# One core, a decoder layer: TensorE multiplies the identity ahead of the waiting steps of the first attention

## The chip, the core and the metric

The kernel runs on one core of a Trainium2 chip. The metric is the device time of one execution in microseconds, median of several. The times name the engines as the profile does: PE (TensorE matmuls), PEld (TensorE weight loads), DVE (VectorE), ACT (ScalarE), POOL (GpSimd) and SP (SyncE, which issues most transfers).

## The reference, cut to what is computed

64 sequences of 128 tokens and 128 features pass through three post-norm blocks. All arithmetic is in fp32.

```python
x = layernorm(x + linear(local_attn(x) + dilated_attn(x), Wo, bo))   # 16 heads of 8, chunks of 16 tokens,
                                                                     # once on neighbours, once on every third token
q, k, v = x @ Wxq + bxq, ctx @ Wxk + bxk, ctx @ Wxv + bxv            # ctx: 77 tokens of 96 features
x = layernorm(x + softmax(q @ k.T / sqrt(128)) @ v)
g, u = einsum('bsh,ehf->ebsf', x, w_gate), einsum('bsh,ehf->ebsf', x, w_up)   # e = 8 experts, f = 512
e_out = einsum('ebsf,efh->ebsh', silu(g) * u, w_down)
x = layernorm(x + einsum('ebsh,bse->bsh', e_out, cw))                # cw: normalised product of two softmaxes over e
```

## The kernel before, in words

The 64 sequences are 16 groups of T = 4. For each group there is an attention part (self-attention, cross-attention, the routing weights; `run_att(g)`) and a feed-forward part (`run_ffn(f, ...)`, 32 chunks: 8 experts times 4 slices of 128). Five engines each walk the same table of 32 steps with three places each; the table `AT` says at which step and place each engine does which piece of attention. `walk(engine, run_ffn, run_att)` interleaves the feed-forward of one group with the attention of the next. The code is written out without loops on the engines, so every instruction of every group is its own.

Only the first attention, `walk("PE", None, run_att(0, first=True))`, has no feed-forward beside it. In its place the engines prepare the expert weights: 24 pieces of 128x512 are loaded by SP into `sh`, split by ACT (L774) into a high part `wH` and by POOL (L1086) into a low part `wL`. After it TensorE waits for all 24 (`piece_lo`) and begins the first feed-forward with L598, L599 and L600 (three matmuls of 128x512 for each product, high and low parts).

TensorE's steps of the first attention, in their order, and the lines that the profile shows for them:

- `xt` (L460, L462) transposes of the inputs; `qk` (L470, L471) and `vn` (L501) projections; `sc_last` and `sc` 0 to 3 (L441) scores. `sc` 1, 2 and 3 are the three steps with b above 0; each waits for POOL's spread queries `qo` (L1044).
- `av` (L532): eight steps (p, phase, h) of 64 or 72 small matmuls each, attention weights times values. The first one waits for the transfers of the values into `Vst`, which SP issues (L363, L368, L372), and for the transposed weights.
- `kv` (L541, L543): keys and values of the cross-attention. `wo` (L550): output projection of the self-attention; it waits for ACT and DVE, which add the two halves of `av`.
- `x1t` (L450): transposes of the first layer norm's result, which waits for DVE, POOL and ACT (L671). `qx` (L562), `sx` (L568), `pt` (L450), `ax` (L580): the cross-attention, each waiting for a copy or softmax step of ACT or DVE.
- `x2t` (L450): transposes of the second layer norm's result, again behind DVE, POOL and ACT. `rt` (L591): router logits. Then the wait for `piece_lo` and for the high and low parts of the result, `x2H` and `x2L`.

In PSUM, `pair[0]` and `pair[1]` serve attention; the three banks `ring` and the bank `y_ps` serve the feed-forward. Neither `ring[2]` nor `y_ps` is written or read in the first attention; the first feed-forward product that uses `ring[2]` is the gate of its second chunk.

Of the kernel before, what the change touches and what calls it, by code (L numbers as in the profile page):

```python
# [34 lines left out]
P = 128  # L35
# [8 lines left out]
T = 4  # L44
# [94 lines left out]
def build_decoder(nc, x, ctx, cst, WqT, WkT, WvT, WoT, bq, bk, bv, bo, Wxq, Wxk, Wxv, bxq, bxk, bxv,  # L139
                  w_router, w_gating, w_gate, w_up, w_down, out):  # L140
    B, L, D = x.shape
    _, LC, DC = ctx.shape
    E, _, F = w_gate.shape
# [9 lines left out]
    with ExitStack() as stack:  # L153
# [21 lines left out]
        ident = cs[:, C_ID:C_ID + P]  # L175
# [251 lines left out]
        def _(pe):  # L427
# [6 lines left out]
            nc_pe.matmul(bias_ps[:, P:2 * P], ones, rows[:, P:2 * P], start=True, stop=True).then_inc(pe_bias, 1)  # L434
            pe.wait_ge(bias_ready, 1)

            def run_att(g, first=False):
                def scores(bank, b, j, q):

# [13 lines left out]
                def step(name, args):  # L453
# [17 lines left out]
                        nc_pe.matmul(t[:, 1, :], wkT[:, :], src, start=True, stop=True).then_inc(pair_done[PAIR["qk"]], 1)  # L471
                    elif name == "sc":
                        b, = args
                        pe.wait_ge(qbd_ready, T * g + b + 1)
                        if b == 0:
                            pe.wait_ge(vS_ready, g + 1)
# [12 lines left out]
                    elif name == "sc_last":  # L489
                        pe.wait_ge(qlast_ready, g + 1)  # L490
                        pe.wait_ge(k_ready, g + 1)
                        pe.wait_ge(pad_ready, g + 1)
                        pe.wait_ge(q_ready, g + 1)
                        bank = pair[PAIR["sc_last"]][:, 0, 0:T * NQ * CHUNK].rearrange("p (b c) -> p b c", b=T)
                        for b in range(T):
                            ins = scores(bank[:, b, :], b, NBLK - 1, [Qbd_last[:, WIN * b + s] for s in range(WIN)])
                        ins.then_inc(pair_done[PAIR["sc_last"]], 1)
                    elif name == "vn":
                        t = pair[PAIR["vn"]]
                        for b in range(T):  # L500
                            ins = nc_pe.matmul(t[:, 0, b * P:(b + 1) * P], xT[:, b, 0:P],  # L501
                                               wvT[:, :],
                                               start=True, stop=True)
                        ins.then_inc(pair_done[PAIR["vn"]], 1)
                    elif name == "av":

                        p, phase, h = args
                        t = pair[PAIR["av"]]
                        if phase == 0 and h == 0:
                            pe.wait_ge(pt_ready, 2 * g + p + 1)  # L510
                        if h == 0 and (p or phase):
                            pe.wait_ge(av_done, 7 * g + 4 * p + 2 * phase)
                        if p == 0 and phase == 0 and h == 0:
                            pe.wait_ge(vloc_in, 16 * LOC_DMAS * (g + 1))
                            pe.wait_ge(vatr_in, 16 * ATR_DMAS * (g + 1))
                            pe.wait_ge(s_ready, 3 * g + 2)
                        pe.sem_inc(av_open, 1)
                        b = 2 * p + h
                        local = [(phase, j, BLK * j + CHUNK * phase, 1, CHUNK) for j in range(NLOC)]
                        s = 1 - phase  # L520
                        far = [(s, NLOC + r, r + DIL * CHUNK * s, DIL, CHUNK) for r in range(DIL)]
                        for j, r, half in PARTS:
                            if half == s:
                                far.append((s, j, DIL * BLK + r, DIL, len(atrous_half(r))))
                        for n in range(max(len(local), len(far))):
                            for x in range(QUAD):
                                for bank, blocks in ((0, local), (1, far)):
                                    if n < len(blocks):
                                        s, j, at, step_, k = blocks[n]
                                        rows = slice(CHUNK * QUAD * s, CHUNK * QUAD * (s + 1))  # L530
                                        at += b * P
                                        ins = nc_pe.matmul(  # L532
                                            t[BLK * x:BLK * (x + 1), bank, at:at + step_ * (k - 1) + 1:step_],
                                            Vcol[rows, b, j, x], Pt[rows, b, j, x // 2, x % 2, 0:k],
                                            start=True, stop=True)
                        ins.then_inc(pair_done[PAIR["av"]] if p and phase and h else av_done, 1)
                    elif name == "kv":
                        pe.wait_ge(ctxT_ready, g + 1)
                        pe.wait_ge(s_ready, 3 * g + 3)
                        t = pair[PAIR["kv"]]  # L540
                        nc_pe.matmul(t[:, 0, 0:T * LC], wxk[:, :], ctxT[:, :], start=True, stop=True)  # L541
                        for b in range(T):
                            ins = nc_pe.matmul(t[0:LC, 1, b * P:(b + 1) * P], ctxT[:, b * LC:(b + 1) * LC],  # L543
                                               wxv[:, :], start=True, stop=True)
                        ins.then_inc(pair_done[PAIR["kv"]], 1)
                    elif name == "wo":
                        pe.wait_ge(oT_ready, g + 1)
                        t = pair[PAIR["wo"]]
                        for b in range(T):
                            ins = nc_pe.matmul(t[:, 0, b * P:(b + 1) * P], oT[:, b, 0:P], woT[:, :],  # L550
                                               start=True, stop=True)
                        ins.then_inc(pair_done[PAIR["wo"]], 1)
                    elif name == "x1t":
                        pe.wait_ge(x1_ready, g + 1)
                        pe.wait_ge(kx_ready, g + 1)
                        pe.wait_ge(vx_ready, g + 1)
                        t = pair[PAIR["x1t"]]
                        transposes(t, x1, P).then_inc(pair_done[PAIR["x1t"]], 1)
                    elif name == "qx":
                        pe.wait_ge(x1T_ready, g + 1)  # L560
                        t = pair[PAIR["qx"]]
                        nc_pe.matmul(t[:, 0, :], wxq[:, :], x1T, start=True, stop=True).then_inc(pair_done[PAIR["qx"]], 1)  # L562
                    elif name == "sx":
                        pe.wait_ge(qx_ready, g + 1)
                        pe.wait_ge(kx_ready, g + 1)
                        t = pair[PAIR["sx"]]
                        for b in range(T):
                            ins = nc_pe.matmul(t[:, 0, b * LC:(b + 1) * LC], QxT[:, b, :], KxT[:, b, :],  # L568
                                               start=True, stop=True)
                        ins.then_inc(pair_done[PAIR["sx"]], 1)  # L570
                    elif name == "pt":
                        pe.wait_ge(ex_ready, g + 1)
                        t = pair[PAIR["pt"]]
                        transposes(t, Px, LC).then_inc(pair_done[PAIR["pt"]], 1)
                    elif name == "ax":
                        pe.wait_ge(pxT_ready, g + 1)
                        pe.wait_ge(vx_ready, g + 1)
                        t = pair[PAIR["ax"]]
                        for b in range(T):
                            ins = nc_pe.matmul(t[:, 0, b * P:(b + 1) * P], PxT[:, b, :], Vx[:, b, :],  # L580
                                               start=True, stop=True)
                        ins.then_inc(pair_done[PAIR["ax"]], 1)
                    elif name == "x2t":
                        pe.wait_ge(x2_ready, g + 1)
                        t = pair[PAIR["x2t"]]
                        transposes(t, x2[g % 2], P).then_inc(pair_done[PAIR["x2t"]], 1)
                    elif name == "rt":
                        pe.wait_ge(x2T_ready, g + 1)
                        t = pair[PAIR["rt"]]
                        for b in range(T):  # L590
                            ins = nc_pe.matmul(t[:, 0, b * 2 * E:(b + 1) * 2 * E], x2T[:, b * P:(b + 1) * P],  # L591
                                               wrg[:, :], start=True, stop=True)
                        ins.then_inc(pair_done[PAIR["rt"]], 1)
# [50 lines left out]
                return chunk  # L644

            walk("PE", None, run_att(0, first=True))
            pe.wait_ge(piece_lo, PIECES)
            walk("PE", run_ffn(0, None, 1), run_att(1))
            for i in range(2, G):
# [507 lines left out]
```

## Time and profile before

| | before |
|---|---|
| device time, median of 3 (lowest, highest) | 1597.39 us (1594.48, 1598.89) |
| the profiled execution's own time | 1597.9 us |
| its span, first to last instruction | 1595.9 us |
| PE busy | 1496.0 us (94%) |
| POOL, ACT, DVE busy | 1132.3, 977.1, 860.2 us |
| mean granted clock of TensorE over the span | 0.962 |

The span is 2.0 us shorter than the execution's own time; what is said of stretches is in microseconds from the span's start. A granted clock of 1.00 is 2.4 GHz and one of 0.50 is 1.2 GHz.

### The profile page before, as it was taken

Reading aid. Unit: us, or ns where it says so; the run is one execution under the profiler, and the core shown is the slowest. Engines: PE = TensorE matmul, PEld = TensorE weight load, DVE = VectorE, ACT = ScalarE, POOL = GpSimd, SP = SyncE. Lnnn points to the kernel's source line nnn. Section 1 sums busy time; section 2 is a strip of 40 time slices with the busy share of each in tenths; the row PEclk is TensorE's granted clock in tenths of the full one; section 3 lists DMA queues with packets and bytes.
Section 4 is the critical chain, followed back from the end, with each engine's and each line's share of the span. In section 5 each row is a group of like instructions: output and inputs, shape, how many; then the busy total and the mean of one; then the engine's idle time right before and its main releaser. Section 6 shows DMA issues by size and latency. Waiting matters only on the chain.

```text
span 1595.9 us, 42228 instructions
## 1 busy us (share of the span) xinstructions
PE 1496.0 (94%) x16902; PEld 1215.1 (76%) x16902; DVE 860.2 (54%) x1754; ACT 977.1 (61%) x1732; POOL 1132.3 (71%) x956
## 2 busy tenths in 40 slices
PE   4479999999899999999999999999999999999996
PEld 3357878788788887888778787887878788787875
DVE  3245565645557474565646455564555646455543
ACT  2345757656576665657656575765657566665753
POOL 5555777868578685767858676786867768686776
PEclk8579999999999999999999999999999999999998
DMA  4311121211112121111202112120111212111010
GB/s 107 111 37 35 37 47 34 57 35 43 42 28 57 35 56 29 45 47 28 57 28 53 39 39 41 33 63 29 44 42 37 47 34 58 29 38 44 28 38 22
DMA packets 145334, 69.93 MB, mean 44 GB/s; under 512 B 90866, under 2 KB 126708, under 8 KB 145140
## 3 DMA queue, kind: packets, MB, share of 16 engines
q1 hardware_dynamic: 143904, 66.80, 16.6%
q8 instruction: 135, 2.21, 0.6%
q10 hardware_dynamic: 1236, 0.44, 0.1%
q14 instruction: 59, 0.48, 0.1%
HBM read 55.35 MB, written 11.83 MB: 42 GB/s over the span
## 4 chain that ended last, share of the span: by engine, by line
PE 91%; issue 4%; POOL 2%; DVE 1%; ACT 1%; ACTq 0%; DMA 0%; POOLq 0%; DVEq 0%
PE ring L598 15%; PE ring L599 15%; PE ring L600 15%; PE y_ps L598 8%; PE y_ps L600 7%; PE y_ps L599 7%; PE pair L532 7%; PE pair L441 6%; PE pair L450 1%; PE pair L543 1%; PE pair L550 1%; PE pair L580 1%; PE pair L562 1%; PE pair L568 1%; PE pair L470 1%
## 5 line engine op out<-in xcount | busy, mean ns | idle before, releaser
L1099 POOL TENSOR_TENSOR hL<-sh,hH 128x512 fp32r<-128x512 f32 x512 | 659.0, 1293 | 329.8 <-ACT hH L781 328.9
L996 DVE TENSOR_TENSOR sh<-sh,ring 128x512 f32<-128x512 f32 x512 | 350.4, 685 | 378.4 <-PE ring L600 266.0
L794 ACT ACTIVATE sh<-ring 128x512 f32<-128x512 f32 x512 | 305.9, 598 | 387.9 <-PE ring L600 385.4
L598 PE MATMUL ring<-x2H,wH 128*128 128x512 f32 x1024 | 428.3, 418 | 4.2 <-DVE x2L L946 3.7
L599 PE MATMUL ring<-x2L,wH 128*128 128x512 f32 x1024 | 404.7, 395 | 0.1
L600 PE MATMUL ring<-x2H,wL 128*128 128x512 f32 x1024 | 404.7, 395 | 0.0
L781 ACT CAST hH<-sh 128x512 fp32r<-128x512 f32 x512 | 313.5, 612 | 1.1 <-DVE sh L996 1.1
L598 PEld LDWEIGHTS ring<-x2H,wH 128*128 128x128 f32 x1024 | 195.4, 191 | 48.6 <-issue 9.7
L600 PEld LDWEIGHTS ring<-x2H,wL 128*128 128x128 f32 x1024 | 194.9, 190 | 43.7
L599 PEld LDWEIGHTS ring<-x2L,wH 128*128 128x128 f32 x1024 | 195.8, 191 | 38.7 <-issue 4.7
L598 PE MATMUL y_ps<-hH,wH 128*128 128x512 f32 x512 | 217.3, 424 | 3.3 <-POOL hL L1099 2.1
L600 PE MATMUL y_ps<-hH,wL 128*128 128x512 f32 x512 | 200.9, 392 | 0.0
L599 PE MATMUL y_ps<-hL,wH 128*128 128x512 f32 x512 | 200.6, 392 | 0.0
L532 PEld LDWEIGHTS pair<-late,Vst 64*32 64x32 f32 x8704 | 103.6, 146 | 68.3 <-issue 68.0
L532 PE MATMUL pair<-late,Vst 64*32 64x16 f32 (+2 forms) x8704 | 114.3, 214 | 39.7 <-issue 38.8
L1095 POOL TENSOR_TENSOR ysum<-ysum,yexp 128x512 f32<-128x512 f32 x112 | 144.3, 1288 | 1.9 <-DVE yexp L975 1.9
L598 PEld LDWEIGHTS y_ps<-hH,wH 128*128 128x128 f32 x512 | 96.7, 189 | 33.3 <-issue 10.2
L1044 POOL TENSOR_TENSOR qo<-qv,cs 128x1024 f32<-128x1024 f32 x64 | 120.7, 1897 | 0.0
L600 PEld LDWEIGHTS y_ps<-hH,wL 128*128 128x128 f32 x512 | 96.4, 188 | 21.2
L599 PEld LDWEIGHTS y_ps<-hL,wH 128*128 128x128 f32 x512 | 96.9, 189 | 19.7 <-issue 3.6
L441 PEld LDWEIGHTS pair<-late,qo 128*64 128x64 f32 x2304 | 89.6, 145 | 26.6 <-POOL qo L1044 13.7
L441 PE MATMUL pair<-late,qo 128*64 128x64 f32 x2304 | 99.3, 248 | 9.7 <-POOL qo L1044 7.8
(130 smaller groups left out, 1632.6 us busy)
## 6 DMA issues: line engine op xcount, KB each, us to landing
cwb<-cwd SPq DMA_DIRECT2D x128, 256.0 KB, 3.3
x_in<-in_x SPq DMA_DIRECT2D x16, 256.0 KB, 3.0
v_loc<-vS SPq DMA_DIRECT2D x64, 64.0 KB, 1.8
Vst<-v_loc SPq DMA_DIRECT2D x128, 32.0 KB, 1.9
out<-yo SPq DMA_DIRECT2D x16, 256.0 KB, 3.7
v_atr<-vS SPq DMA_DIRECT2D x48, 64.0 KB, 2.0
Vst<-v_loc SPq DMA_DIRECT2D x192, 8.0 KB, 1.7
Vst<-v_atr SPq DMA_DIRECT2D x128, 24.0 KB, 2.1
```

Of the source, the lines that this page charges most:

```text
L441: ins = nc_pe.matmul(bank[BLK * 2 * s:BLK * 2 * (s + 1)], q[s], keys(Kq[:, :, b, :], j, s), start=True, stop=True)
L450: ins = nc_pe.transpose(t[0:n_out, 0, b * k:(b + 1) * k], s, ident[0:k, 0:k])
L532: ins = nc_pe.matmul(t[BLK * x:BLK * (x + 1), bank, at:at + step_ * (k - 1) + 1:step_], Vcol[rows, b, j, x], Pt[rows, b, j, x // 2, x % 2, ...
L598: nc_pe.matmul(dst, wH[(slice(None), *w)][:, a:a + P], rh, start=start, stop=False)
L599: nc_pe.matmul(dst, wH[(slice(None), *w)][:, a:a + P], rl, start=False, stop=False)
L600: return nc_pe.matmul(dst, wL[(slice(None), *w)][:, a:a + P], rh, start=False, stop=stop)
L781: sc.copy(hH[:, n % 4, :], sh[:, n % 4, :]).then_inc(hH_ready, 1)
L794: sc.activation(sh[:, n % 4, :], ring[2 * (NCH * f + n) % 3][:, :], ACT.Silu).then_inc(silu_ready, 1)
L996: ve.tensor_tensor(sh[:, n % 4, :], sh[:, n % 4, :], ring[(2 * (NCH * f + n) + 1) % 3][:, :], ALU.mult)\
L1044: po.tensor_tensor(Qbd[:, b % 2], Qr[:, b, 0:SBLK].rearrange("p j (s k) -> p (j s) k", s=WIN) .unsqueeze(2).broadcast_to([P, n, QUAD, CHUNK]),
L1095: po.tensor_tensor(ysum[:, :, :], ysum[:, :, :], yexp[:, :, :], ALU.add).then_inc(sum_done, 1)
L1099: po.tensor_tensor(hL[:, n % 4, :], sh[:, n % 4, :], hH[:, n % 4, :].bitcast(F32), ALU.subtract)\
```

## The change

A helper `keep_warm(n)` issues n matmuls whose both operands are the identity: the stationary one is the 128x128 identity, the moving one is the same identity read four times, 512 columns in all. The result goes to `ring[2]`, and nobody reads it. It waits for nothing and signals nothing. It is called in the first attention alone, each time ahead of a step's own waits: once each ahead of `sc` 1, 2 and 3; three times ahead of the first `av` step and once ahead of the three later `av` steps with h = 0; three times ahead of `x1t`; four times ahead of `x2t`; and twice after the walk, ahead of the wait for `piece_lo`. That is 3 + 6 + 3 + 4 + 2 = 18 products.

```diff
+            def keep_warm(n):
+
+                for _ in range(n):
+                    nc_pe.matmul(ring[2][:, :], ident, ident.unsqueeze(1).broadcast_to([P, T, P]), start=True, stop=True)
+
...
                     elif name == "sc":
                         b, = args
+                        if first and b:
+                            keep_warm(1)
                         pe.wait_ge(qbd_ready, T * g + b + 1)
...
                         p, phase, h = args
+                        if first and h == 0:
+                            keep_warm(1 if p or phase else 3)
                         t = pair[PAIR["av"]]
...
                     elif name == "x1t":
+                        if first:
+                            keep_warm(3)
                         pe.wait_ge(x1_ready, g + 1)
...
                     elif name == "x2t":
+                        if first:
+                            keep_warm(4)
                         pe.wait_ge(x2_ready, g + 1)
...
             walk("PE", None, run_att(0, first=True))
+            keep_warm(2)
             pe.wait_ge(piece_lo, PIECES)
```

## Rows read from the trace of the kernel before

**Rows 1.** The page: busy time by engine (part 1), chain that ended last (part 4).

```profile
PE 1496.0 (94%) x16902; PEld 1215.1 (76%) x16902; DVE 860.2 (54%) x1754; ACT 977.1 (61%) x1732; POOL 1132.3 (71%) x956
...
PE 91%; issue 4%; POOL 2%; DVE 1%; ACT 1%; ACTq 0%; DMA 0%; POOLq 0%; DVEq 0%
```

**Rows 2.** Stretches: length, busy (count) PE, PEld, DVE, ACT, POOL; clock, DMA, GB/s.

```profile
25.00:30.00 5.00, 3.83 (x64) 3.57 (x64) 0.10 (x1) 0.00 (x0) 5.00 (x4) 0.51 0.32 67
...
70.00:75.00 5.00, 3.55 (x9) 1.58 (x9) 0.00 (x0) 2.30 (x4) 3.03 (x4) 0.50 0.64 181
...
95.00:100.00 5.00, 4.97 (x16) 4.14 (x17) 0.51 (x1) 1.50 (x3) 0.00 (x0) 0.50 0.34 68
100.00:105.00 5.00, 5.00 (x23) 3.44 (x21) 2.91 (x5) 3.78 (x10) 2.03 (x3) 0.98 0.23 65
...
25.00:100.00 75.00, 35.88 (x744) 29.82 (x745) 21.76 (x53) 24.00 (x44) 43.26 (x36) 0.50 0.31 83
```

**Rows 3.** Timeline of PE up to the last scores: start, length, instructions [idle before].

```profile
15.89 2.07 PE L470 MATMUL pair<-xT,wqT 128*128 128x512 f32 x2 [0.68 <-ACT xT L687]
...
26.03 3.83 PE L441 MATMUL pair<-late,qo 128*64 128x64 f32 x64 [2.19 <-POOL qo L1044]
...
37.48 1.98 PE L441 MATMUL pair<-late,qo 128*64 128x64 f32 x32 [3.32 <-POOL qo L1044]
```

**Rows 4.** Timeline of all engines: ACT's first exponentials.

```profile
34.14 1.16 ACT L719 ACTIVATE big<-big 128x1152 f32<-128x1152 f32 x1
```

**Rows 5.** Timeline of SP's queue: the last four transfers ahead of `av`.

```profile
41.43 1.88 SPq L372 DMA_DIRECT2D Vst<-v_atr  x4
```

**Rows 6.** Timeline of PE during `av`.

```profile
45.05 2.35 PE L532 MATMUL pair<-late,Vst 64*32 64x16 f32 x175 [5.59 <-issue]
49.72 1.76 PE L532 MATMUL pair<-late,Vst 64*32 64x16 f32 x127 [2.32 <-issue]
54.06 1.92 PE L532 MATMUL pair<-late,Vst 64*32 64x16 f32 x127 [2.58 <-issue]
57.84 1.40 PE L532 MATMUL pair<-late,Vst 64*32 64x16 f32 x115 [1.86 <-issue]
```

**Rows 7.** DMA queues from 44 to 64 us: the queue that fetches instructions.

```profile
q8 instruction: 4, 0.07, 1.3%
```

**Rows 8.** Timeline of PE after `av`, first group.

```profile
62.06 1.92 PE L550 MATMUL pair<-woT,qo 128*128 128x128 f32 x8
69.51 1.11 PE L450 MATMUL pair<-cs,big 128*128 128x128 f32 x4 [5.53 <-ACT big L671]
...
71.30 2.07 PE L562 MATMUL pair<-big,wxq 128*128 128x512 f32 x2 [0.68 <-ACT big L736]
...
79.52 2.08 PE L580 MATMUL pair<-big 77*128 77x128 f32 x8 [0.67 <-ACT big L756]
87.62 1.12 PE L450 MATMUL pair<-cs,x 128*128 128x128 f32 x4 [6.02 <-ACT x L671]
89.41 1.89 PE L591 MATMUL pair<-wrg,big 128*128 128x16 f32 x8 [0.68 <-ACT big L760]
95.03 0.77 PE L598 MATMUL ring<-x2H,wH 128*128 128x512 f32 x1 [3.73 <-DVE x2L L946]
```

**Rows 9.** Timeline of PE: the same steps in the second group.

```profile
159.05 0.60 PE L450 MATMUL pair<-cs,big 128*128 128x128 f32 x4
160.88 1.02 PE L562 MATMUL pair<-big,wxq 128*128 128x512 f32 x2
...
171.33 1.05 PE L580 MATMUL pair<-big 77*128 77x128 f32 x8
...
182.24 0.96 PE L591 MATMUL pair<-wrg,big 128*128 128x16 f32 x8
```

**Rows 10.** Timeline of PE: its first idle time after 95 us.

```profile
105.50 0.91 PE L441 MATMUL pair<-late,qo 128*64 128x64 f32 x16 [0.29 <-POOL qo L1053]
```

**Rows 11.** Waits of PE from 110 to 1580 us: in total, times, longest.

```profile
PE pair L532 <- issue: 26.5, 26, 2.1
```

## The prediction

> **What bounds the kernel now.** I read the page first: PE is busy 94% of the span and makes up 91% of the chain that ended last, so behind the first attention the end moves with TensorE [rows 1]. Then the stretches: TensorE's clock is granted at 0.50 (1.2 GHz) from about 25.1 us, just behind the end of 25 to 30 with its 0.51, until 100.2 us, 0.2 us into the stretch with 0.98 [rows 2]. In those 75 us PE is busy 35.88 us only. That is the stretch that the change works on. There PE is not the bound but one link of a chain, so the timeline must say which of its steps others wait for. The page shows a clock of 1.00 before 25 us, yet `qk` took 2.07 us [rows 3], as `qx` did at 0.50 [rows 8], against 1.02 us in the second group [rows 9]: the first 20 us ran at the low clock too.
>
> **Price of one product.** `qk` is the nearest row: a 128x512 fp32 product is two matmuls in 2.07 us at 1.2 GHz and 1.02 us at 2.4 GHz, of which about 0.36 and 0.17 us are the tail of the last one. Back to back I take 1.71 us and 0.85 us each, and four instructions: two weight loads and two matmuls. Eighteen make 72 instructions and 15 to 31 us of TensorE time. Each call stands where PE is idle, but an instruction queued there can still end too late, so I go gap by gap.
>
> **Scores.** `sc` 0 and 1 run back to back, 3.83 us from 26.03 [rows 3]; the product between them ends `sc` 1 at 31.6 instead of 29.9. DVE's maximum and subtraction (2.5 us) then end at 34.1, and ACT's exponentials began at 34.14 anyhow [rows 4]: hidden, with nothing to spare. `sc` 3 waits 3.32 us for POOL [rows 3] and covers its product. `av` cannot start before 45.05, since SP issues its last transfers until 43.3 [rows 5] and was issuing without a break before that; the 5.59 us of idle time ahead of it [rows 6] hold three products even at 1.2 GHz (5.13 us). So up to 45.05: 0. If the cover of `sc` 1 were gone, 1.7 us would still fall ahead of the transfers.
>
> **`av`.** PE stops three times with no releaser, and between stops it runs 127 or 128 matmuls with as many weight loads: 256 instructions [rows 6]. Four transfers of the instruction queue, 0.07 MB, fall into this stretch [rows 7]. I read it so: TensorE's code comes in blocks of 256, and the next block is there 3.8 to 4.3 us after this one was entered (49.72 to 54.06 to 57.84). The last block is entered at 57.84 with 115 pairs of `av` left of its 128. Nine products lie ahead of the end of `av` now, 36 instructions or 18 pairs. 115 + 18 is 133: five pairs of `av` fall into another block, which isn't there before 57.7 + 3.8 = 61.5 us, against 59.3 for the end before. The products inside `av` otherwise vanish in such stops; the last one (1.71 us at 1.2 GHz) lies in this last block and costs nearly the same if the block came at once. Bounds: +0.85 (no stop, full clock) to +2.5; I take **+2.1**. `kv` and `wo` follow directly and I expect them at 1.2 GHz, as before: 0.
>
> **`x1t` to `ax`.** Three products fit into the 5.53 us gap [rows 8] at either clock. With `kv` and `wo` ahead of them PE is busy about 10 us on end; the clock rose at 100.2 after 5.17 us of that, so it is high when `x1t` comes, or has just been. At full clock `x1t` would save 0.51, `qx` 1.05, `ax` 1.03 [rows 8, 9]; `sx` and `pt`, not shown, are like `ax` and `x1t`: 4.1 us in all. But PE was busy 3.55 of 5 us there at the low clock [rows 2], would be busy about half as long at the high one, and no product stands ahead of `qx` to `ax`. I expect the clock to fall again in the middle. Bounds 0 to -4.1; I take **-1.1**, nearer to the row that shows no rise in 75 us.
>
> **`x2t`, `rt`.** Four products are 6.84 us at 1.2 GHz against a gap of 6.02 [rows 8]; `ax` and they make nine busy us on end, so the clock rises on the way and they just fit. Delay 0 to +0.8, taken 0. `x2t` then saves 0.52 and `rt` 0.93 [rows 8, 9]: **-1.4**.
>
> **The start of the feed-forward.** From 95.03 [rows 8] to 100.2 PE works on end at 1.2 GHz, and its first idle time after is 0.29 us at 105.5 [rows 10]; a full clock from the start would save half of 5.17, 2.6 us. The two last products fit into the 3.73 us gap, but leave some 2 us idle ahead of L598, and the clock may fall just there. Bounds 0 to -2.6; I take **-1.0**.
>
> **The blocks of code behind it.** All later code lies 72 instructions further on. In the main part PE stops for code 26 times in `av`, 26.5 us [rows 11]. I replayed these stops with blocks of 256 moved by 72 and a block time of 3.7 to 4.3 us: by how far PE's queue is taken to run ahead, the sum changes by +0.6 to -5 us. I take **-2.0**.
>
> Sum: 2.1 - 1.1 - 1.4 - 1.0 - 2.0 = -3.4 us. From the profiled execution's 1597.9, which lies 0.5 above the median shown, that is 1594.5, or 1594.0 on the median's scale.
>
> A rule of the Trainium skill speaks for more. "TensorE: Matmul & The Clock Gate", section Terms, prices a throttled time at that time times (1 - K/N), here one half. By it the 75 us at 0.50 would cost 37.5 us, and the sum would be about 1560. The trace bears out the two levels but not the price, since what PE did in that stretch was 35.88 us long [rows 2] and mostly waited on others.
>
> **Rivals.**
> - *The clock holds from `x1t` on and at the start of the feed-forward.* For it: the products fill the two longest gaps. Against it: the thin stretch from `qx` to `ax`. Then 2.1 - 4.1 - 1.4 - 2.6 - 2.0 = -8.0: 1589.4. Chance 0.20.
> - *The products do not raise the clock where it counts, or it falls before each step.* Then only their price is left: +2.1 at `av`, +0.8 at `x2t`, -2.0 behind: +0.9, 1598.3. Chance 0.15.
> - *Slower: the moved blocks.* One mechanism: 72 instructions further on, block ends come to lie so that the `av` stretch of each of the 15 later groups meets more of them. A stop is about 1 us [rows 11]; half a stop more for each group is +7.5, with -1.4 ahead of it +6: 1603.5. It decides from +6.2 us over the groups, 0.41 us each. The replay speaks against it. Chance 0.07.
> - *All PE work in the 75 us counts.* Half of 35.88 is 18 us at most, and 37.5 by the stretch's length: 1560 to 1580. Against it: the 5.5 and 6.0 us gaps wait for DVE, POOL and ACT, `av` for transfers and code [rows 6, 8]. Chance 0.03.
> - My forecast, a part of the gain: 0.55.
>
> **How the numbers follow.** A measurement of this kernel can tell about 0.3%, 4.8 us, from no change. My forecast with its terms' bounds spans 1590 to 1598, a sixth of it beyond -4.8; the first rival lies mostly beyond. Faster: 0.09 + 0.17 + 0.03, so 0.29. Slower: the third rival and a bit of the second, 0.08. Same: 0.63. The range reaches from the first rival's middle to past the second: 1588.5 to 1600.
>
> **What would show it.** In the profile after: 18 more products on the line of `keep_warm`, 36 more matmuls; `av` still starting at 45.05, four stops in it and its end near 61.5; clock 1.00 somewhere between 28 and 45, by 70 us, and before 90; the first transposes at 0.6 us, and `ax` still near 2 us; the first L598 near 94.5 to 95. The stops for code after 110 us should sum to about 2 us less than before. The prediction is wrong if `av` ends at 59 to 60 us (blocks don't work so), if the clock stays up through `ax` (then it is too small a gain), or if the stops of the main part grow.

## The result, and the profile after

| | before | after |
|---|---|---|
| device time, median of 6 (lowest, highest) | 1596.07 us (1593.86, 1599.31) | 1584.17 us (1579.37, 1588.66) |
| ratio after to before, 95% interval | | 0.9921 (0.9903 to 0.9939) |
| the profiled execution, its span | 1597.9, 1595.9 us | 1583.46, 1581.5 us |
| mean granted clock over the span | 0.962 | 0.979 |

The change makes the kernel 0.79% faster, 12 us. I had forecast 1594.0 and a range from 1588.5, and "no difference" as the likeliest outcome.

The first attention comes first. These are PE's rows of its timeline after the change (L440 is the product of the identity, L541 is `av`, L550 to L559 `kv` and `wo`, L455 the transposes, L573, L579 and L591 `qx`, `sx` and `ax`, L604 `rt`, L611 the first feed-forward matmul, L446 scores).

```profile
27.54 2.08 PE L440 MATMUL ring<-cs 128*128 128x512 f32 x2
...
44.83 1.70 PE L541 MATMUL pair<-late,Vst 64*32 64x16 f32 x144 [1.84 <-issue]
46.46 1.12 PE L440 MATMUL ring<-cs 128*128 128x512 f32 x2
47.52 0.35 PE L541 MATMUL pair<-late,Vst 64*32 64x16 f32 x17
49.67 1.34 PE L541 MATMUL pair<-late,Vst 64*32 64x16 f32 x111 [1.80 <-issue]
50.95 1.52 PE L440 MATMUL ring<-cs 128*128 128x512 f32 x2
52.40 0.34 PE L541 MATMUL pair<-late,Vst 64*32 64x16 f32 x14
54.23 1.56 PE L541 MATMUL pair<-late,Vst 64*32 64x16 f32 x128 [1.49 <-issue]
58.11 0.29 PE L541 MATMUL pair<-late,Vst 64*32 64x10 f32 x2 [2.32 <-issue]
58.33 2.07 PE L440 MATMUL ring<-cs 128*128 128x512 f32 x2
60.33 1.87 PE L541 MATMUL pair<-late,Vst 64*32 64x16 f32 x128
...
63.63 1.15 PE L559 MATMUL pair<-woT,qo 128*128 128x128 f32 x8
64.61 2.74 PE L440 MATMUL ring<-cs 128*128 128x512 f32 x6
70.30 0.66 PE L455 MATMUL pair<-cs,big 128*128 128x128 f32 x4 [2.95 <-ACT big L685]
71.63 1.72 PE L573 MATMUL pair<-big,wxq 128*128 128x512 f32 x2 [0.68 <-ACT big L750]
74.13 1.99 PE L579 MATMUL pair<-KxT,big 128*128 128x77 f32 x8 [0.78 <-ACT big L763]
...
79.51 2.08 PE L591 MATMUL pair<-big 77*128 77x128 f32 x8 [0.67 <-ACT big L770]
81.37 5.74 PE L440 MATMUL ring<-cs 128*128 128x512 f32 x8
87.61 0.65 PE L455 MATMUL pair<-cs,x 128*128 128x128 f32 x4 [0.50 <-ACT x L685]
88.94 1.06 PE L604 MATMUL pair<-wrg,big 128*128 128x16 f32 x8 [0.68 <-ACT big L774]
89.86 1.96 PE L440 MATMUL ring<-cs 128*128 128x512 f32 x4
93.73 0.47 PE L611 MATMUL ring<-x2H,wH 128*128 128x512 f32 x1 [1.91 <-DVE x2L L960]
...
101.77 0.91 PE L446 MATMUL pair<-late,qo 128*64 128x64 f32 x16 [0.28 <-POOL qo L1067]
```

Read against [rows 6, 8, 10]: the last block of `av` is entered at 58.11 instead of 57.84 with two pairs ahead of the product, and `av` ends near 62.2 instead of 59.2. `x2t` starts at 87.61 as before (87.62). Then it goes faster: the feed-forward starts 1.3 us sooner and at 2.4 GHz (0.47 us for its first matmul instead of 0.77), and the first scores of the second group start at 101.77 instead of 105.50. So the first attention and the start of the feed-forward give **3.7 us** in this execution; in a second profile of the same kernel (`change_again` below) it is 1.3 us. The stretches, with the columns of [rows 2]:

```profile
25.00:100.00 75.00, 54.49 (x794) 33.60 (x795) 23.38 (x55) 26.74 (x52) 44.06 (x37) 0.78 0.32 87
...
70.00:75.00 5.00, 3.25 (x10) 1.59 (x11) 0.00 (x0) 3.05 (x6) 3.79 (x4) 0.70 0.56 164
75.00:80.00 5.00, 2.75 (x12) 2.17 (x12) 1.61 (x4) 2.62 (x6) 3.91 (x4) 0.50 0.33 98
...
95.00:100.00 5.00, 5.00 (x24) 3.52 (x23) 2.13 (x3) 4.04 (x11) 1.28 (x1) 1.00 0.46 130
```

The mean clock of the 75 us is 0.78 instead of 0.50, and yet it is low again where `qx` to `ax` run.

From the first scores of the second group to the end there are 1581.5 - 101.8 = 1479.7 us, against 1595.9 - 105.5 = 1490.4 before: **10.7 us** of the 14.4 between the two profiled executions. Nothing is changed there but the place of the code. The waits of PE in this part (in total, times, longest), after:

```profile
PE pair L541 <- issue: 22.1, 28, 1.7
PE pair L550 <- issue: 2.2, 1, 2.2
...
PE ring L612 <- issue: 0.7, 2, 0.5
```

That is 25.0 us; before it was 30.4, of which [rows 11] show 26.5 and these two rows of the same view, both of `kv`, the rest:

```profile
PE pair L541 <- issue: 2.3, 1, 2.3
PE pair L543 <- issue: 1.6, 1, 1.6
```

And the clock: in the main part before, it was low for 34 us in nine falls, after for 24 us in seven. (The last 11 and 8 us of the two spans, low in both, are not counted, here and in the table below.) An `av` stretch of each kernel shows how the two can hang together, around the fifth group; it is one chosen pair of stretches, before above, after below, in two fences:

```profile
410.00:430.00 20.00, 16.50 (x508) 12.74 (x510) 5.29 (x7) 6.12 (x9) 7.61 (x6) 0.83 0.07 16
```

```profile
406.00:426.00 20.00, 19.16 (x598) 15.48 (x597) 8.50 (x12) 9.39 (x14) 10.27 (x8) 1.00 0.06 17
```

Before, two long stops in `av` (1.4 and 2.1 us) left PE idle 3.5 of the 20 us, and the clock fell, a mean of 0.83; after, PE was idle 0.84 us and the clock stayed at 1.00.

### The profile page after: what moved, and what is told of

It reads as the page before. It is cut to its first block, busy times and chain, and to the rows that moved or that the text cites. A ratio compares the mean times of both kernels' runs of the same rounds, so it can differ in the third digit from the quotient of the medians.

```text
span 1581.5 us, 42300 instructions
## 1 busy us (share of the span) xinstructions
PE 1506.2 (95%) x16938; PEld 1213.3 (77%) x16938; DVE 859.8 (54%) x1754; ACT 976.5 (62%) x1732; POOL 1131.5 (72%) x956
## 4 chain that ended last, share of the span: by engine, by line
PE 92%; issue 3%; POOL 2%; ACT 1%; DVE 1%; ACTq 0%; DMA 0%; POOLq 0%; DVEq 0%
PE ring L611 15%; PE ring L612 15%; PE ring L613 15%; PE y_ps L611 8%; PE y_ps L613 7%; PE y_ps L612 7%; PE pair L541 7%; PE pair L446 6%; PE pair L455 1%; PE pair L552 1%; PE pair L591 1%; PE pair L579 1%; PE pair L573 1%; PE pair L559 1%; PE pair L475 1%
## 5 line engine op out<-in xcount | busy, mean ns | idle before, releaser
L611 PE MATMUL ring<-x2H,wH 128*128 128x512 f32 x1024 | 426.2, 416 | 1.9 <-DVE x2L L960 1.9
L611 PEld LDWEIGHTS ring<-x2H,wH 128*128 128x128 f32 x1024 | 194.4, 190 | 44.9 <-issue 6.3
L611 PE MATMUL y_ps<-hH,wH 128*128 128x512 f32 x512 | 216.7, 423 | 3.3 <-POOL hL L1113 2.1
L541 PEld LDWEIGHTS pair<-late,Vst 64*32 64x32 f32 x8704 | 103.8, 146 | 64.5 <-issue 64.5
L541 PE MATMUL pair<-late,Vst 64*32 64x16 f32 (+2 forms) x8704 | 114.5, 214 | 30.0 <-issue 29.5
L611 PEld LDWEIGHTS y_ps<-hH,wH 128*128 128x128 f32 x512 | 96.4, 188 | 33.6 <-issue 10.5
L446 PEld LDWEIGHTS pair<-late,qo 128*64 128x64 f32 x2304 | 88.6, 144 | 26.1 <-POOL qo L1058 11.8
L446 PE MATMUL pair<-late,qo 128*64 128x64 f32 x2304 | 98.4, 246 | 6.6 <-POOL qo L1058 4.8
```

Of the source, the lines that this page charges most:

```text
L446: ins = nc_pe.matmul(bank[BLK * 2 * s:BLK * 2 * (s + 1)], q[s], keys(Kq[:, :, b, :], j, s), start=True, stop=True)
L541: ins = nc_pe.matmul(t[BLK * x:BLK * (x + 1), bank, at:at + step_ * (k - 1) + 1:step_], Vcol[rows, b, j, x], Pt[rows, b, j, x // 2, x % 2, ...
L611: nc_pe.matmul(dst, wH[(slice(None), *w)][:, a:a + P], rh, start=start, stop=False)
```

## Experiments

Two questions: is it the displaced code or the work of the products, and which products are worth anything? To displace code without work I used a small product, four instructions like the large one:

```python
def tiny(n):
    for _ in range(n):
        nc_pe.matmul(ring[2][0:32, 0:16], ident[:, 0:32], ident[:, 0:16], start=True, stop=True)
```

All diffs are against the changed kernel. "Shift" is the number of instructions by which the later code has moved. Every time stands beside the kernel before as run with it. "Main part" is the span less the start of the second group's first scores, in the profiled execution; "code" is what PE waits with no releaser between 108 and 1565 us; "low" is the time at the low clock in the main part.

| run | shift | ratio to before (95%) | first scores | main part | code | low |
|---|---|---|---|---|---|---|
| before | 0 | 1 | 105.5 | 1490.4 | 30.4 | 34 |
| the change | 72 | 0.9921 (0.9903 to 0.9939) | 101.8 | 1479.7 | 25.0 | 24 |
| the change again | 72 | 0.9937 (0.9916 to 0.9958) | 104.2 | 1480.1 | 25.2 | 24 |
| tiny72 | 72 | 0.9987 (0.9973 to 1.0002) | 107.9 | 1479.8 | 24.2 | 24 |
| pad72 | 72 | 0.9955 (0.9937 to 0.9974) | 104.1 | 1484.8 | 26.3 | 31 |
| late72 | 72 | 0.9939 (0.9919 to 0.9959) | 100.0 | 1481.9 | 24.8 | 27 |
| start72 | 72 | 0.9937 (0.9914 to 0.9959) | 103.0 | 1485.4 | 26.5 | 31 |
| latept72 | 72 | 0.9917 (0.9892 to 0.9941) | 99.0 | 1476.7 | 24.6 | 17 |
| latept72 again | 72 | 0.9914 (0.9883 to 0.9946) | 101.2 | 1487.2 | 28.2 | 31 |
| tiny16 | 16 | 0.9996 (0.9979 to 1.0014) | 105.9 | 1494.8 | 32.0 | 38 |
| warm256 | 256 | 0.9986 (0.9968 to 1.0005) | 105.1 | 1494.3 | 32.7 | 38 |
| pad256 | 256 | 0.9995 (0.9978 to 1.0013) | 106.5 | 1489.8 | 29.8 | 34 |
| late208 | 208 | 0.9952 (0.9936 to 0.9967) | 101.0 | 1486.3 | 29.7 | 27 |
| pad136 | 136 | 0.9993 (0.9972 to 1.0014) | 105.6 | 1485.0 | 28.1 | 27 |

The last four columns are of one execution each, and that one is not always typical: of twelve executions it was the fastest for tiny72, the slowest for tiny16 and for warm256, and the third slowest for pad72 and pad256. So these columns make the gap between the shifts look wider than it is. An estimate that leans on them less takes the difference of the medians to the kernel before, less the difference of the first scores. It gives for the main part -4.9 to -8.7 us in the eight runs with a shift of 72 (mean -7.0; -8.2 and -6.6 for the change, -4.9 for tiny72, -6.0 for pad72), and -0.1, -1.2 and -2.9 us for tiny16, warm256 and pad256, -1.1 and -2.7 us for pad136 and late208.

**tiny72.** Every large product made small, in its own place.

```diff
-                            keep_warm(1)
+                            tiny(1)
...
-            keep_warm(2)
+            tiny(2)
```

> Each of the 18 products of the identity is replaced, at its own place, by a product of 32 stationary and 16 moving columns: the same four instructions each, 72 in all, but next to no work. Theory S (most of the gain is that the later code lies 72 instructions further on against the blocks of 256 in which it arrives, so that the main part stops less for code and the clock falls less often): the first attention ends as before, its first scores of the second group at about 105.5 us, and the main part is 8 to 11 us shorter; 1586 to 1588 us, 8 below the kernel before. Rival W (the gain is the work of the products, a clock held up; where the code lies does not matter): 1596, no different from the kernel before.

Measured: 1595.20 us against 1597.70. By its number this is what rival W expected, not theory S: the gain is 2.5 us, and the interval includes no gain. The profiled execution is the fastest of the twelve, 1589.8 us. Its main part is 1479.8 us, and that it equals that of the change to 0.1 us is luck: with first scores 2.4 us later than before it gives 8.2 us, and the medians differ by 2.5, so that about 4.9 us are left for the main part of a typical execution. These are PE's rows of its timeline around the end of `av` (L546; L445 is the small product):

```profile
57.30 0.29 PE L445 MATMUL ring<-cs 128*32 128x16 f32 x2
57.52 1.46 PE L546 MATMUL pair<-late,Vst 64*32 64x16 f32 x123
61.43 0.30 PE L546 MATMUL pair<-late,Vst 64*32 64x11 f32 x5 [2.44 <-issue]
```

Five pairs of `av` lie in a new block and wait 2.44 us for it, as the prediction had it (five pairs, 61.5 us). Theory S expected a first attention as before and missed this; for the main part its sign is borne out, its size is not shown here. The change has the same shift, and neither of its two intervals touches that of tiny72. So the work of the products is worth something too: 0.50% to 0.66%, 8 to 10.5 us, by the ratios, of which the first scores show 3.7 to 6.2 us. Where the rest comes from is open.

**warm256.** The change in full and 184 more instructions.

```diff
                             keep_warm(3)
+                            tiny(23)
...
             keep_warm(2)
+            tiny(23)
```

> The change in full, and 46 of the small products more, half ahead of the transposes of the first layer norm and half ahead of the first feed-forward: 184 instructions, so that the later code is moved by 256 in all, which is to say by nothing. Theory S: what the first attention gives stays, 3.7 us less up to 1 us for the small products; what the main part gave goes; 1592 to 1594. Rival W: as the change, 1584 to 1585.

Measured: 1596.09 against 1597.70. With the shift undone, the main part is long again (1494.3) with 32.7 us of waits for code, though every product is there; this is the slowest of twelve executions, but the median too is above the 1592 to 1594 of theory S and far above the 1584 to 1585 of rival W. The first scores came at 105.1, not near 102: `av` ended at 63.1, the clock rose too late for `kv` and `wo`, and the feed-forward began at 97.1. So this run shows that the products don't shorten the main part; it does not show their gain in the first attention.

**late72.** The nine products ahead of scores and `av` left out.

```diff
                         if first and b:
-                            keep_warm(1)
+                            pass
...
-                            keep_warm(1 if p or phase else 3)
+                            tiny(0 if p or phase else 0)
...
                             keep_warm(3)
+                            tiny(4)
...
             keep_warm(2)
+            tiny(5)
```

> The products ahead of the scores and of the weights-times-values steps are left out (9 of 18), those ahead of the two layer norms' transposes and of the feed-forward stay, and nine small products ahead of the feed-forward and the first transposes keep the shift at 72. Theory S: the weights-times-values steps end near 59.3 us again instead of 62.2, the feed-forward starts 1 to 2 us sooner than in the changed kernel and at the full clock, and the main part is as in the changed kernel: 1582 to 1583, 13 to 14 below the kernel before. Rival W: half of the products gone, less of the gain: 1588 to 1592.

Measured: 1585.76 against 1597.70. The first scores come at 100.0, 1.8 us sooner than in the change; the whole, expected 3 us faster than it was, is no different from the change. The nine early products are worth nothing, or cost a little as the profile has it.

**tiny16.** Four small products, 16 instructions, nothing else; the calls ahead of scores, `av` and `x2t` are gone.

```diff
-                            keep_warm(3)
+                            tiny(2)
...
-                            keep_warm(4)
+                            pass
...
-            keep_warm(2)
+            tiny(2)
```

> No product of the identity; four small products, 16 instructions in all, ahead of the first transposes and of the feed-forward. Theory S: a replay of the stops of both traces with blocks moved by 16 gives a main part 1 us shorter to 4 us longer than without a shift, far from what it gives for 72: 1595 to 1600. Rival W: 1596. A third reading, that any displacement of the code helps, would give 1585 to 1590.

Measured: 1598.05 against 1597.70. Not any displacement helps.

**pad72, pad256, pad136.** 18, 64 and 34 small products ahead of `x1t`, and none anywhere else.

```diff
-                            keep_warm(3)
+                            tiny(18)
```

> No product of the identity. All 18 small products (72 instructions) stand together ahead of the first layer norm's transposes, where TensorE is idle 5.5 us, and none in the weights-times-values steps. Theory S: the first attention is as in the kernel before (end of those steps 59.3 us, feed-forward from 95.0, first scores of the second group 105.5), and the main part is 6 to 10 us shorter: 1588 to 1592. Rival W (only a clock held up in the first attention gives anything): no difference from the kernel before.

> The same with 64 small products, 256 instructions, in the same place (2.3 us, inside the same idle time). Theory S: the code meets its blocks as in the kernel before and neither the first attention nor the main part changes: no difference, within 0.1%. A third reading, that the small products themselves or any displacement helps, would give as much as the run with 18.

> Small products alone, 34 in the place of the earlier 18: a shift of 136 instructions. The replay gives a main part of 1471 us from the trace of before and 1477 from that of after, 7 to 9 shorter than without a shift and 1 to 4 longer than with 72: 4 to 9 us below the kernel before. If only 72 helped, no difference.

Measured: 1587.67 and 1593.20 against 1595.08, and 1592.28 against 1593.26. The first pair is the cleanest: 72 instructions that compute nothing anyone wants make the kernel 0.45% faster, 7.4 us; 256 of them make no difference. The profile of pad72 puts 5.6 us of this into the main part. Its first scores come 1.4 us sooner than before: `av` ended 0.5 us sooner, and the clock rose at 97.7 instead of 100.2 us. It was also up for a while ahead of `x1t` (0.90 in 65 to 67.5 us), but so it was in tiny16 (0.91), which has two small products there, and in pad256 it stayed at 0.50; I take this for chance of the execution and not for work of the products. The waits of PE, first of pad72, then of pad256:

```profile
PE pair L546 <- issue: 23.5, 31, 1.9
PE pair L555 <- issue: 2.6, 1, 2.6
PE ring L617 <- issue: 0.2, 1, 0.2
```

```profile
PE pair L546 <- issue: 25.8, 30, 2.1
PE pair L555 <- issue: 2.3, 1, 2.3
PE pair L557 <- issue: 1.5, 1, 1.5
PE ring L616 <- issue: 0.2, 1, 0.2
```

pad256 was not hidden as expected. Its 128 small matmuls ran 7.01 us at 1.2 GHz instead of the 2.3 us that I had put, no idle time was left ahead of `x1t`, and the first scores came 1.0 us later. pad136 misses its expectation of 4 to 9 us: about 1 us, though its profiled main part was 5.4 us shorter than that of before.

**start72.** Only the last six products.

```diff
-                            keep_warm(3)
+                            tiny(12)
```

(and nothing ahead of scores and `av`, as in late72).

> Only the last six products stay, four ahead of the second layer norm's transposes and two ahead of the feed-forward; twelve small ones ahead of the first layer norm's transposes keep the shift at 72. Theory: the clock rises during the four, the feed-forward starts 1 to 1.5 us sooner (93.6 to 94) and at 2.4 GHz, the first scores of the second group come at 102 instead of 105.5; the three products ahead of the first layer norm's transposes were worth 1 to 2 us in their own run. 1584 to 1588. If instead the last six give nothing without the three ahead, the feed-forward starts at 95.0 at the low clock and the time is that of the run with small products alone, 1588 to 1592.

Measured: 1584.48 against 1595.08. PE's rows of the timeline from `x2t` on:

```profile
87.06 0.66 PE L460 MATMUL pair<-cs,x 128*128 128x128 f32 x4 [1.38 <-ACT x L690]
88.39 1.06 PE L609 MATMUL pair<-wrg,big 128*128 128x16 f32 x8 [0.68 <-ACT big L779]
89.30 2.93 PE L440 MATMUL ring<-cs 128*128 128x512 f32 x4
93.18 0.76 PE L616 MATMUL ring<-x2H,wH 128*128 128x512 f32 x1 [0.94 <-DVE x2L L965]
```

`x2t` and `rt` are fast, but in this execution the clock fell again during the last two products (two of them took 2.93 us), and the feed-forward began at the low clock (0.76). What the six products give is seen for `x2t` in every profile that has them, for `rt` in all but one (1.83 us in latept72_again), and is a matter of luck for the feed-forward's start.

**late208.** The nine late products with 43 small ones, a shift of 208; nothing ahead of scores and `av`, as in late72.

```diff
                             keep_warm(3)
+                            tiny(21)
...
             keep_warm(2)
+            tiny(22)
```

> The nine late products as in the earlier run with nine, and small ones until the shift is 208 instead of 72. The replay gives a main part of 1468.5 us from one trace and 1471 us from the other for a shift of 208, against 1470 and 1473 for 72 and 1480 and 1484 for none. Theory S with the replay: equal to the run with nine late products and 72, 1583 to 1587. If 72 is special for another reason: 8 to 10 us slower than that.

Measured: 1587.88 against 1595.08. The ratio overlaps that of late72, which has the same nine products, and the main part of 1486.3 us lies within those of 72 (1476.7 to 1487.2) and below those of 0, 16 and 256: 72 need not be the only good place. By the estimate from the medians (-2.7 us) it is a worse one; these runs don't settle it.

**change_again, latept72 and latept72_again.** The changed kernel, and the nine late products with one more ahead of `pt`:

```diff
                     elif name == "pt":
+                        if first:
+                            keep_warm(1)
                         pe.wait_ge(ex_ready, g + 1)
```

> The changed kernel itself, beside the next two on one chip. 11 to 13 us below the kernel before; the first attention gives 3.7 of it, the displaced code the rest.

> The nine late products (none ahead of the scores and of the weights-times-values steps), one more ahead of the cross-attention's weight transposes, where TensorE is idle 1.6 us, and eight small ones, 72 instructions in all. Theory: the extra one keeps the clock up through the cross-attention, so that its last step takes 1.05 instead of 2.08 us; the feed-forward starts at 91 to 92 us; 2 to 3 us faster than the changed kernel, if what is counted in the profiles (first scores of the second group at 100.0 against 101.8) is what the time shows. If the profiles' difference is only the place of the clock's steps in one execution, no difference from the changed kernel.

> The fastest kernel so far once more, on its own. If its 6 us over the changed kernel (1579.5 against 1585.4, intervals of the ratios that overlap) are real, its ratio to the kernel before stays at 0.989 to 0.993, 2 to 4 us of it from the feed-forward's earlier start; if they were luck of five executions, the ratio goes back to that of the changed kernel, 0.992 to 0.994.

Measured: the change 1585.41 and latept72 1579.45, beside 1593.26 of the kernel before; later latept72 again 1588.12 beside 1601.06. The change missed its expectation of 11 to 13 us: it is 7.9 us below. latept72 is 6 us faster than the change and not 2 to 3, and kept its ratio when run again. PE's rows of latept72 from `sx` (L585) to the feed-forward (L619):

```profile
72.25 1.99 PE L585 MATMUL pair<-KxT,big 128*128 128x77 f32 x8 [0.78 <-ACT big L772]
74.03 2.00 PE L440 MATMUL ring<-cs 128*128 128x512 f32 x2
75.82 1.13 PE L460 MATMUL pair<-cs,big 128*77 128x128 f32 x4
77.62 1.16 PE L599 MATMUL pair<-big 77*128 77x128 f32 x8 [0.67 <-ACT big L779]
78.61 3.60 PE L440 MATMUL ring<-cs 128*128 128x512 f32 x8
84.80 0.66 PE L460 MATMUL pair<-cs,x 128*128 128x128 f32 x4 [2.59 <-ACT x L694]
86.13 1.07 PE L612 MATMUL pair<-wrg,big 128*128 128x16 f32 x8 [0.68 <-ACT big L783]
```

The one product more joins `sx` and `pt` into one busy stretch, the clock rises in it, and `ax` takes 1.16 us instead of 2.08. The ratio was 0.9917 and 0.9914, against 0.9921 and 0.9937 of the change. It is the fastest of these kernels by its ratio, both times faster than the kernel before by 0.8 to 0.9%; that it beats the change is likely, by a few us, but the intervals overlap.

## Why the prediction was wrong

**The step that failed is "the blocks of code behind it".** I had -2.0 us from a replay that gave +0.6 to -5. Measured are -10.7 us in the pair of profiles, about -8 us if the medians of the change are taken less its first scores, and -7.4 us in the time of pad72, which has no large product at all. The mechanism was right: warm256 has the change's work without its main part, pad72 gains without the work, and pad256 does not gain. In the profiled executions the eight with a shift of 72 have main parts of 1476.7 to 1487.2 us, mean 1482.0; the four with 0, 16 or 256 have 1489.8 to 1494.8, mean 1492.3. All eight lie below all four, and by the estimate from the medians all eight (-4.9 us and beyond) lie below all others (-2.9 us at most). That the sign came out as gain was luck: the 18 products were not counted for it, and pad136, another place, gives about nothing.

**Where the -2.0 was too small.** The replay counted stops alone. They fell by more than it had: from 30.4 to 25.0 us in the change, 5.4 us, just past its largest figure (26.5 to 22.1 in the row of `av` that [rows 11] show). What it left out is a second price of a stop. A stop leaves PE idle within `av`, whose matmuls are small, and the clock can fall there; the feed-forward's dense matmuls behind it then run at 1.2 GHz. The table gives both parts. Waits for code: 25.6 us in the mean of the eight, 31.2 in the four, 5.6 apart. Time at the low clock: 26.0 against 35.8, 9.8 apart, of which half, 4.9 us, would be lost if dense work fills it. Together 10.5, for a difference of 10.4.

This splitting is an estimate from the profiles, and they make the second part too large. The mean granted clock is known for every execution, not for the profiled ones alone, and twice (1 - clock) times the span is its time at the low clock. In the mean of twelve executions tiny72 has 4.1 us less of it than the kernel before run with it, where the profiles have 11.0 less, and pad72 has 7.3 less against 11.3. Among executions of one and the same kernel, 1 us more at the low clock goes with 0.5 us more time (203 executions), so the clock does cost what is put here; but how much of it the moved code gives back stays open, and no run takes away the falls and leaves the stops.

**The first attention: right in mechanism, with two terms mis-sized** (`kv` and `wo`, and the start of the feed-forward). By the terms of the sum, from the profile after:

- Scores: taken 0. ACT's exponentials began at 34.12 against 34.14, and `av` at 44.83 against 45.05. Right.
- `av`: taken +2.1, measured +3.0. Blocks were right: tiny72 shows the stop, and so does the second profile of the change, where five pairs waited 1.10 us and `av` ended at 61.1, +1.8. In the first profile the last product ran at 1.2 GHz (2.07 us) and filled the time in which the new block came, so there are three stops, not the four that I had written.
- `kv` and `wo`: taken 0, measured -2.2. From the end of `av` to the end of `wo` it was 4.7 us before, and is 2.6 now: the clock rose at 61.8 us, where the product and 128 `av` matmuls had kept PE busy since 58.1. This paid most of the delay back. In part it was luck of this execution: in the second profile the three steps took 4.2 us.
- `x1t` to `ax`: taken -1.1. The delay of 0.8 us at the start of `x1t` was gone at the start of `ax`, so -0.8. Right; as argued, the clock fell in the middle.
- `x2t`, `rt`: taken -1.4, measured -1.3, with no delay by the four products. Right.
- Start of the feed-forward: taken -1.0, measured -2.4 in this execution (the clock did not fall in the 1.9 us gap). In the second run of the change it did: the first scores came at 104.2, 9.6 us after the feed-forward's start instead of 8.0.

Sum of the first attention and the start: taken -1.4, measured -3.7, and -1.3 in the second profile.

**The rival of the Trainium skill's rule** fell: the clock of the 75 us rose from 0.50 to 0.78, which by the Trainium skill, "TensorE: Matmul & The Clock Gate", section Terms, would be worth 0.28 x 75, an estimate of about 21 us. The stretch gave 3.7 us. **The rival with a held clock** had a larger first attention (-6.0) than came true in the change; latept72, with one product more in the thin stretch, had its first scores 6.5 us sooner than before. **The slower rival**, the moved blocks, was the right mechanism with the wrong sign. Of the chance that I gave to faster, 0.29, 0.20 came from the two rivals on the clock and 0.09 from the bounds of the forecast; no rival had the blocks gain, though their term had the widest bounds of all.

**Still open** is how to compute the best shift. The replay of these experiments, made anew with both traces, placed 208 and 136 near 72; measured, 136 gives about nothing in the time, and 208 is undecided. The waits for code follow the shift (24 to 28 us at 72, 30 to 33 at 0, 16 and 256), but 136 with its 28 us shows that they alone don't tell the time, and when a fall of the clock follows a stop I can't say from these runs. Single executions of one kernel lie up to 20 us apart in these runs (1582.59 to 1602.88 for the kernel before, beside latept72), which is more than the effect; only medians and the means over profiles tell it.

## What to carry to other kernels

In a program written out without loops, look at where an engine stops with no releaser: if the matmuls between two stops number the same again and again, as the 127 or 128 pairs here, the stops are probably for code, and an added instruction can move all that come after it. A change that adds instructions must be compared with one that adds as many empty ones, or its gain may be that of the place. One profile per kernel is not enough for that: here the profiled execution was now the fastest and now the slowest of twelve. Work that keeps TensorE's clock up paid here ahead of dense work or a chain of TensorE's own steps (the nine late products), and showed no gain where transfers set the time (the nine early ones).

## What the runs showed of the hardware

- TensorE's instructions came in blocks of 256 in this kernel: 127 or 128 pairs of weight load and matmul between stops, and four transfers of the instruction queue, 0.07 MB, in the 20 us that [rows 7] show. In the first attention a block was there 3.8 to 4.6 us after the one ahead of it was entered, and short matmuls (127 or 128 in about 1.5 to 1.9 us) ran out of it. Adding 72 instructions made the kernel 0.45% faster (pad72, 0.9937 to 0.9974); adding 256 made no difference (pad256, 0.9978 to 1.0013).
- Stops among small matmuls can cost nearly as much again: in the stretch of 410 to 430 us before, two stops took 3.5 us, the clock fell during the second, and dense matmuls ran 5.5 us at 1.2 GHz behind it, an estimate of 2.7 us lost. How often a stop brings a fall is not shown.
- The small products were no cheap filler: 128 of their matmuls took 7.01 us at 1.2 GHz (pad256), 92 took 3.3 us at 2.4 GHz in two places (warm256). They did not raise the clock either: in pad256 PE was busy without a break from 61.4 to 71.3 us, and the granted clock stayed at 0.50.
